# Codebook gathers during attention: one TensorE step awaited by each gather, in place of seven per head released by softmax steps

### Which function is being tuned?

```python
x = layernorm(x + attention0(x))       # 512 tokens x 512, 32 heads of 128, 8 K/V heads, causal softmax
x = layernorm(x + codebook_ffn(x))     # below
x = layernorm(x + linear_attention(x))
x = layernorm(x + int_ffn(x))

def codebook_ffn(x):                   # codebook 8192 x 8; idx_gate and idx_up 1376 x 64, idx_down 512 x 172
    Wg = codebook[idx_gate].reshape(1376, 512)
    Wu = codebook[idx_up].reshape(1376, 512)
    Wd = codebook[idx_down].reshape(512, 1376)
    g, u = x @ Wg.T, x @ Wu.T
    return (silu(g) * u) @ Wd.T
```

### What was edited?

`keep_pace` waits for other events during attention. Before, the seven gathers of a head waited for the negated row maxima (`neg_done`), for the copies of the transposed probabilities of the head before (`t_hi`), for exponentials (`exp_done`) and for the scaled probabilities (`probs_ready`). After, `attention_pace` walks the plan of attention, counts the matmuls and transposes of each step, and gives gather n the first step whose running count reaches (n + 0.5)/224 of the total. Each gather waits for the semaphore that TensorE raises at the end of that step. The number of gathers in attention, their order, the waits of all other engines and the pacing in the codebook stage stay as they are.

```diff
--- before.py
+++ after.py
@@ -902,7 +902,6 @@
                       "turned w_high w_ready g_made u_made silu inner h_high h_ready down_made down_out")
         ACC_BANK, WORK_BANK = 6, 7
         CHUNKS_ALL = ROUNDS_ALL // CHUNK_ROUNDS
-        PER_HEAD = 7
         LAST_GATHER_ROUND = first_round(FT - 1)
 
         def work_bank(kind, t, i=0):
@@ -935,22 +934,38 @@
             for k in "qo":
                 e.wait_ge(aw_ready[k], KV_HEADS * W_PARTS[k])
 
+        def attention_pace():
+
+            at, steps = 0, []
+            for step in a_plan:
+                kind = step[0]
+                if kind in "KQVO":
+                    at += 48
+                    steps.append((at, "unit_made", unit_no[step]))
+                elif kind == "S":
+                    at += 30
+                    steps.append((at, "scores_made", head_no(*step[1:]) + 1))
+                elif kind == "T":
+                    at += 2 * len(PIECES[step[3]][1])
+                    steps.append((at, "t_made", head_no(*step[1:3]) * 3 + step[3] + 1))
+                elif kind == "PV":
+                    at += 3 * (4, 3, 3)[step[3]]
+                    if step[3] == 2:
+                        steps.append((at, "pv_made", head_no(*step[1:3]) + 1))
+            return [next((name, count) for done, name, count in steps if done * A_GATHERS >= (n + 0.5) * at)
+                    for n in range(A_GATHERS)]
+
         def keep_pace(pool, n):
 
-            head, place = divmod(n, PER_HEAD)
-            if head < HEADS:
-                if place == 0:
-                    pool.wait_ge(a["neg_done"], head + 1)
-                elif place in (1, 3, 5):
-                    if head:
-                        pool.wait_ge(a["t_hi"], (head - 1) * 3 + (place + 1) // 2)
-                elif place in (2, 4):
-                    pool.wait_ge(a["exp_done"], head * TILES + place)
-                else:
-                    pool.wait_ge(a["probs_ready"], head + 1)
+            if n < A_GATHERS:
+                name, count = a_pace[n]
+                pool.wait_ge(a[name], count)
             else:
-                later = n - HEADS * PER_HEAD
-                pool.wait_ge(b["cand_made"], 1 + later * LAST_GATHER_ROUND // (FT * N_CODES - HEADS * PER_HEAD))
+                later = n - A_GATHERS
+                pool.wait_ge(b["cand_made"], 1 + later * LAST_GATHER_ROUND // (FT * N_CODES - A_GATHERS))
+
+        A_GATHERS = 224
+        a_pace = attention_pace()
 
         def b_gpsimd(pool):
```

### Where does the old version spend its time?

One profiled execution on the slowest core, in us unless ns is written; L12 is line 12 of the kernel. 1 busy time (PEld: TensorE's weight loads), 2 busy tenths in 40 slices (PEclk: granted clock), 3 DMA queues, 4 the chain that ended last, 5 costly groups with the idle time before them and its releaser, 6 DMA issues.

```text
span 1802.8 us, 25067 instructions; the slowest of 8 cores (1733.5 to 1802.8 us)
## 1 busy us (share of the span) xinstructions
PE 1671.4 (93%) x8380; PEld 1392.8 (77%) x8380; DVE 1420.3 (79%) x2461; ACT 1209.5 (67%) x2101; POOL 875.1 (49%) x774
## 2 busy tenths in 40 slices
PE   6888889898899999999999999999999799999987
PEld 4767777677678878888888888888897788888875
DVE  3666666656599989898989899898987677777776
ACT  2544444444399889898989788898986456666655
POOL 2454444544356556565656565565620444454530
PEclk9899999999899999999999999999999999999998
DMA  5112220221145444444544454444443444444443
GB/s 130 29 43 69 69 65 3 61 61 26 34 109 118 96 108 97 104 112 97 113 100 110 96 117 94 113 97 103 112 114 98 129 141 155 158 143 142 151 152 101
DMA packets 137727, 178.97 MB, mean 99 GB/s; under 512 B 28704, under 2 KB 72352, under 8 KB 137600
## 3 DMA queue, kind: packets, MB, share of 16 engines
q1 hardware_dynamic: 115072, 174.51, 32.1%
q0 software_dynamic: 22528, 2.86, 6.1%
HBM read 176.33 MB, written 0.97 MB: 98 GB/s over the span
## 4 chain that ended last, share of the span: by engine, by line
PE 68%; DVE 15%; issue 6%; ACT 6%; another core or an unknown queue 4%; DMA 1%; SPq 0%; ACTq 0%; DVEq 0%
PE banks L1015 35%; PE bank L1034 9%; PE bank L427 4%; PE bank L429 4%; PE bank L428 4%; PE banks L427 3%; PE banks L429 3%; PE banks L428 3%; DVE rounded_a L433 2%; DVE plain_c L1566 2%; DVE rounded_c L1546 2%; DVE plain_c L1569 2%; PE banks L684 1%; ACT plain_a L757 1%
## 5 line engine op out<-in xcount | busy, mean ns | idle before, releaser
L972 POOL DMA_INDIRECT a_rows<-in_codebook_dram,codes_at x576 | 575.7, 999 | 527.2 <-PE banks L1015 177.2
L1015 PE MATMUL banks<-rounded_b 128*128 128x512 f32 (+1 forms) x2784 | 689.0, 390 | 4.4 <-issue 2.3
L1015 PEld LDWEIGHTS banks<-rounded_b 128*128 128x128 f32 x2784 | 520.2, 188 | 118.0 <-DVE rounded_b L1178 3.3
L1188 DVE SCALAR_TENSOR_TENSOR rounded_b<-fp_b,entry_number,banks 128x1024 fp32r<-128x1024 f16 (+1 forms) x348 | 440.4, 1265 | 74.0 <-PE banks L1015 60.1
L1119 ACT ACTIVATE fp_b<-fp_b,less_row 128x512 f16<-128x512 f16 (+1 forms) x580 | 387.1, 705 | 46.1 <-PE banks L1015 41.4
L1123 ACT ACTIVATE rounded_b<-fp_b,one 128x512 fp32r<-128x512 f16 (+1 forms) x580 | 388.1, 707 | 3.8
L1178 DVE TENSOR_SCALAR rounded_b<-fp_b,row_number 128x512 fp32r<-128x512 f16 (+1 forms) x812 | 350.4, 479 | 1.4 <-PE bank L429 1.4
L433 POOL TENSOR_TENSOR rounded_cl<-plain_cw,rounded_cw 128x1024 fp32r<-128x1024 f32 x64 | 169.2, 2664 | 246.7 <-ACT rounded_cw L1342 246.7
L1034 PE MATMUL bank<-rounded_b 128*128 128x512 f32 (+1 forms) x696 | 214.1, 394 | 2.2 <-DVE rounded_b L1188 1.9
L972 POOL DMA_INDIRECT early_b<-in_codebook_dram,codes_at x128 | 129.4, 1011 | 87.8 <-PE banks L1015 55.9
L1034 PEld LDWEIGHTS bank<-rounded_b 128*128 128x128 f32 x696 | 129.4, 188 | 33.8 <-DVE rounded_b L1188 4.8
(11 more groups left out here) (202 smaller groups left out, 2956.0 us busy)
## 6 DMA issues: line engine op xcount, KB each, us to landing
fp_b<-code_rows_dram SPq DMA_DIRECT2D x174, 512.0 KB
a_rows<-in_codebook_dram,codes_at POOLq DMA_INDIRECT x576
plain_a<-in_w_q_dram SPq DMA_DIRECT2D x8, 1024.0 KB
plain_a<-in_w_o_dram SPq DMA_DIRECT2D x8, 1024.0 KB
plain_cw<-in_l_k_dram SPq DMA_DIRECT2D x16, 512.0 KB, 4.8
plain_cw<-in_l_v_dram SPq DMA_DIRECT2D x16, 512.0 KB, 4.1
plain_cw<-in_l_q_dram SPq DMA_DIRECT2D x16, 512.0 KB, 4.0
plain_cw<-in_l_g_dram SPq DMA_DIRECT2D x16, 512.0 KB, 4.0
```

The source lines that it names most:

```text
L972: pool.indirect_dma_start(fetched(t)[0:m, at:at + CODE], None, codebook, bass.IndirectOffsetOnAxis(ap=codes_at[0:m, t, c:c + 1], axis=0)). ...
L1015: op = pe.matmul(bank_pairs[n % CAND_RING][:, i, 0:width[n]], part[:, blk, :], row_hot[:, n % HOT_RING, blk, 0:width[n]], start=blk == 0, ...
L1188: dve.scalar_tensor_tensor(out=masked[n % CAND_RING][:, :, 0:width[n]], in0=round_codes(1, n).unsqueeze(1).to_broadcast([P, 2, width[n]]), ...
```

### How fast was the old version?

| | before |
|---|---|
| timed runs, us | 1809.24, 1874.10, 1938.31 (median 1874.1) |
| the profiled execution, us | 1804.6 |
| its span on the slowest core (core 7), us | 1802.8 |
| spans of the 8 cores, us | 1733.5 to 1802.8 |
| TensorE busy (matmul), share of the span | 93% |
| VectorE busy | 79% |
| ScalarE busy | 67% |
| GpSimd busy | 49% |
| granted clock of dies 0 and 1 (median core) | 0.950, 0.980 |

### What was predicted before the run?

TensorE was taken to bound attention; VectorE's 7 us gain, perhaps a third showing on TensorE, took about 2 us off 1804.6, giving 1803 us with later stages unchanged. The range was 1785 to 1880 us.

### Did it help?

The kernel now needs 3.4% less time.

| | before | after |
|---|---|---|
| median of 10 timed runs each, us | 1844.75 | 1758.67 |
| lowest and highest, us | 1809.24, 1938.31 | 1744.98, 1857.53 |
| ratio after/before | | 0.9658, 95% interval 0.9575 to 0.9742 |
| the profiled execution, us | 1804.6 | 1754.5 |
| its span on core 7, us | 1802.8 | 1752.7 |

The ratio leaves out the executions that were disturbed, and so is not the quotient of the two medians. The change makes the kernel 3.4% faster (by the interval 2.6 to 4.3%); I had forecast no difference. On core 7 the span shrank by 50.1 us.

What follows compares the result with a forecast made beforehand.

Steps and rivals of the forecast that it cites:

- The gathers themselves are off the path: Attention: GpSimd is busy 189.4 us, but nobody waits for its data before the codebook stage; only moved starts count.
- Spreading the gathers speeds VectorE's scaling of the probabilities by 15%: Attention's softmax: 108 operations of about 0.41 us gain 7 us, perhaps a third showing on TensorE, about 2 us.
- TensorE bounds attention: Attention, 50 to 450 us: TensorE is busy for 351.3 of 400 us, leaving 48.7 us idle.
- Afterwards one gather about every 2.1 us: GpSimd in attention: an estimated spacing, 224 gathers over some 460 us, in place of bursts 1.21 us apart.
- evenly spread they could cost 0.2 us each: Attention's low-part subtractions before transposes: 224 losses, 45 us, giving 1850 us; slower by over 2% had 7%.

### Why was the prediction wrong?

- **"The gathers themselves are off the path; what can reach the end is VectorE slowed by a running gather, about 2 us."** This step failed. Nobody waits for the data, but the gathers act on the path through TensorE's signals, the semaphore updates at the end of its steps, and the sum had that term at nothing. While GpSimd prepared gathers one right after another, these updates came up to 7.3 us late on one die, and ScalarE and VectorE started that much later: 245 of 768 such signals on cores 4 to 7 were over 0.3 us late before, 427 us in sum, and 63 after, 82 us in sum. On cores 0 to 3 none was late, before or after. That is the main cause of the gain: on the slowest core the heads of attention (marked by VectorE's last low part of transposed probabilities) ended at 426.2 us instead of 478.6, and its span fell from 1802.8 to 1752.7 us.
- **That spacing, and not the place, makes the gain** is shown by two kernels. The changed one with its gathers in bursts of seven, still released by TensorE's steps, took as long as the kernel before (ratio 0.9995, interval 0.993 to 1.0059), with 164 of 768 signals late. The kernel before with three tiny memsets after each gather, which put the gathers 1.48 us apart in place of 1.21 and changed no wait, came out at a ratio of 0.970 (0.9604 to 0.9795), with 125 late.
- **That it takes DMAs of the software queue, which GpSimd prepares,** is shown by three more kernels, each the one before with its 224 gathers of attention replaced. With only narrow memsets after the same waits, no signal was late and the ratio was 0.9451. With wide memsets of 533 ns in their place none was late either (0.9578). With the same number of DMAs of the same size issued by the sync engine after the same waits none was late (0.9598).
- **"Spreading the gathers speeds VectorE's scaling of the probabilities by 15%, 7 us in sum and 2 us on TensorE."** This term was off. The scaling takes 408 ns in the median after and 410 before, and ranges up to 626 ns instead of 600. A faster scaling is no part of the gain.
- **"TensorE bounds attention; between 50 and 450 us all its idle time is 48.7 us."** The number was right and was the clue. I read it as waits of the softmax chain that the gathers can't touch. The window also ended before the heads did: up to their end the slowest core's TensorE was idle for 74.1 us, of which 38.9 went, and its busy time for the same 2042 matmuls fell by 13.5 us more. The same instructions left cores 2 and 3 with 48.8 us of busy TensorE in each 50 us while cores 4 to 7 had 43.4 to 44.2 (means of nine windows from 50 to 500 us). On core 7 the largest wait of ScalarE for transposes, 60.0 us between 60 and 400 us, was given as "remote", that is, as released when no instruction of the program had just ended; on core 2 no such wait was. I didn't look at other cores than the slowest before I called the wait the chain's.
- **"Afterwards one gather about every 2.1 us; evenly spread they could cost 0.2 us each, 45 us in all."** The opposite of the loss came, and the gathers are not evenly spread: 111 of 223 still follow within 1.4 us, in rows of up to four. What went are the 20 rows of seven.
- **The time.** I said 1803 us, with a range from 1785 to 1880 us, and 87% for within 2%. Measured were 1758.67 us and a ratio of 0.9658. The range was wide on the wrong side: the scatter of the timed runs before pulled it up, and nothing was allowed for a mechanism that I had not priced.

What stays open: by which path preparing a gather holds TensorE's updates and no others'; why it is one die, that of cores 4 to 7 in the comparison of the two kernels and that of cores 0 to 3 on the two chips of the experiments, though the sequences stay with their cores; and whether the writing of the descriptors by GpSimd or their reading by the DMA engines does it, as both went when the DMAs were issued from the sync engine. None of the kernels takes these apart.

One rival is untested. The cores with late signals are those on which the trace lacks most records of semaphore updates while GpSimd gathers (1261 to 1435 kept from 100 to 400 us, against 4213 to 4215 on cores 2 and 3), so the recording itself may take part in the delay. Every execution on record, the timed ones too, gives span and granted clock of each core, so none is known to have run without recording. Whether such an execution loses this time too is not shown.

### What carries over to other kernels?

Look at the spans of all cores before looking at one: when cores run the same instructions and one group is 3% longer at an equal or higher clock, compare the same step on a core of each, and ask which engine's signals arrive late. Small DMAs prepared by GpSimd are not free just because nobody waits for their data: keep them apart (here 1.48 us between starts in place of 1.21 took 3.0% off, and rows of one to four did far less harm than rows of seven), or issue them from a hardware queue where the addresses allow it. A wait put down to "remote", on an engine whose producer has long ended, is a finding and not noise; one put down to "issue" may only lack a record.

### What did the runs show of the hardware that I had not expected?

- TensorE's semaphore updates for ScalarE and VectorE came up to 7.3 us late (3.0 us after the change, 11.2 us with the old waits and pauses between the gathers) beside GpSimd's gathers. In the kernel before, 145 of the 148 late updates of transposes are recorded within 30 ns of the waiting engine's start, so what is late is the update and not the engine that waits. Meanwhile signals from VectorE and ScalarE passed at once: in the kernel before, VectorE's first instruction after the exponentials came 33 ns (median) after ScalarE's last, on cores with and without late signals alike.
- The effect grows with the gathers begun in the 4 us before a step's end. In the kernel before, late were 25 of 100 signals with two, 157 of 407 with three, 63 of 81 with four, and none of 180 with one or none. After the change it was 49 of 252 with three.
- It struck four cores of eight, and on the same four the trace lacks about a third to two thirds of the update records wherever GpSimd gathers, in the codebook stage too, where few updates are late (24 recorded as late from 600 to 1000 us on cores 4 to 7 of the kernel before, by at most 1.4 us). In the profiled execution before, cores 0 and 1 ran attention at a granted clock of 0.81 and ended its heads at 452 us; cores 4 to 7, at 0.86 to 1.00, ended them at 467 to 479 us.
- After the change a rest of it remains: cores 4 to 7 end the heads at 412 to 426 us, and cores 0 to 3 at 402 to 403 us; 63 of 768 signals are still late on cores 4 to 7.
